# Unit-matrix multiplications in the waits of TensorE, in the feed-forward tail of a two-layer kernel

**Profiler page.** One profiled execution on the slowest core, in us unless ns is written; L12 is line 12 of the kernel. 1 busy time (PEld: TensorE's weight loads), 2 busy tenths in 40 slices (PEclk: granted clock), 3 DMA queues, 4 the chain that ended last, 5 costly groups with the idle time before them and its releaser, 6 DMA issues.

```text
span 840.8 us, 17402 instructions
## 1 busy us (share of the span) xinstructions
PE 713.0 (85%) x6973; PEld 279.8 (33%) x6973; DVE 686.0 (82%) x1183; ACT 579.0 (69%) x1129; POOL 140.4 (17%) x279
## 2 busy tenths in 40 slices
PE   4968899999999878887588999999999999997286
PEld 4523334433443344433231222222222222234265
DVE  5598797779778656996769999999999999875864
ACT  1242777777777758777434899999999899886260
POOL 6223000000000233431531000000000000023140
PEclk9875999999999998999766999999999999999588
DMA  8690011101100000003630010101101000000001
GB/s 281 194 272 28 4 42 40 42 4 41 41 5 3 2 1 1 0 2 112 151 126 27 3 40 3 40 3 41 32 11 41 2 3 4 2 3 2 1 1 50
DMA packets 25548, 35.66 MB, mean 42 GB/s; under 512 B 5705, under 2 KB 12580, under 8 KB 25124
## 3 DMA queue, kind: packets, MB, share of 16 engines
q1 hardware_dynamic: 25468, 34.55, 14.9%
HBM read 20.52 MB, written 14.02 MB: 41 GB/s over the span
## 4 chain that ended last, share of the span: by engine, by line
PE 46%; DVE 36%; ACT 8%; issue 5%; POOL 3%; DMA 1%; SPq 0%; POOLq 0%; DVEq 0%; ACTq 0%
PE ps L1489 16%; DVE nmax L1110 13%; PE ps L1458 10%; DVE nmax_far L1110 10%; PE ps L1429 6%; ACT probs L834 4%; PE ps L1398 2%; DVE nmax_far L1113 2%; POOL rstd L566 1%; ACT OS L823 1%; DVE bn L997 1%; DMA X<-x_in 1%; PE ps L1734 1%; PE ps L1471 1%; PE ps L1513 1%
## 5 line engine op out<-in xcount | busy, mean ns | idle before, releaser
L834 ACT ACTIVATE probs<-ps 128x512 f32<-128x512 f32 (+1 forms) x832 | 438.0, 579 | 118.3 <-PE ps L1458 65.1
L1110 DVE TENSOR_REDUCE nmax<-ps 128x2 f32<-128x1024 f32 (+1 forms) x224 | 266.1, 1200 | 14.8 <-PE ps L1429 9.8
L1489 PE MATMUL ps<-probs,Vx 128*9 128x256 f32 x3328 | 250.7, 377 | 9.7 <-ACT OS L823 7.6
L1110 DVE TENSOR_REDUCE nmax_far<-ps 128x2 f32<-128x1024 f32 (+1 forms) x160 | 190.6, 1191 | 9.8 <-PE ps L1429 8.7
L1429 PE MATMUL ps<-TK,TQ 48*128 48x512 bf16 (+3 forms) x896 | 164.8, 380 | 33.8 <-DVE nmax L1110 15.7
L1458 PE MATMUL ps<-TQ,TK 51*128 51x512 bf16 (+3 forms) x896 | 161.7, 369 | 5.7 <-ACT probs L834 1.8
L1458 PEld LDWEIGHTS ps<-TQ,TK 51*128 51x128 bf16 x896 | 41.3, 93 | 167.5 <-ACT probs L834 151.7
L1489 PEld LDWEIGHTS ps<-probs,Vx 128*9 128x9 f32 x3328 | 51.8, 88 | 125.2 <-issue 66.4
L615 POOL TENSOR_TENSOR nmax<-nmax,zeros 128x16 bf16<-128x16 f32 x32 | 7.0, 220 | 467.5 <-DVE nmax L1118 406.3
L1429 PEld LDWEIGHTS ps<-TK,TQ 48*128 48x128 bf16 x896 | 43.1, 95 | 78.7 <-DVE nmax L1110 37.2
L1438 PE MATMUL ps<-half_bf 64*128 64x128 bf16 (+2 forms) x384 | 28.6, 227 | 0.0
(11 more groups left out here) (240 smaller groups left out, 807.3 us busy)
## 6 DMA issues: line engine op xcount, KB each, us to landing
stack<-arena SPq DMA_DIRECT2D x8, 768.0 KB, 4.2
TQ<-stack SPq DMA_DIRECT2D x32, 192.0 KB, 3.6
TK<-stack SPq DMA_DIRECT2D x32, 192.0 KB, 4.5
stack<-arena SPq DMA_DIRECT2D x8, 512.0 KB, 4.5
stack<-arena SPq DMA_DIRECT2D x8, 256.0 KB, 2.4
arena<-down_in SPq DMA_DIRECT2D x1, 1536.0 KB, 7.9
X<-x_in SPq DMA_DIRECT2D x2, 512.0 KB, 6.8
TMP<-rope_in SPq DMA_DIRECT2D x1, 1024.0 KB, 11.2
```

Of the source, the lines that this page charges most:

```text
L834: act.activation(probs[:, s % 2, j, 0:width], ps[:, second_bank(L, n, s, j), 0:width], ACT.Exp, scale=SCALE).then_inc(exps, 1)
L1110: dve.tensor_reduce(dst[:, :, pairs[0]], ps[:, at:at + 2, 0:keys], AX.X, ALU.max, negate=True)\
L1489: ins = pe.matmul(ps[32 * j:32 * j + VW, VALUE_BANK, q0:q1], Vx[:, n, kt, j, :], probs[:, s % 2, j, off:off + q1 - q0], start=(first and p ...
```

**Starting point.**

| what | value |
|---|---|
| median of 3 runs | 839.66 us (836.37 to 842.17) |
| the profiled execution's own time | 842.61 us |
| its span | 840.8 us |
| PE, PEld busy | 713.0 us (85%), 279.8 us (33%) |
| DVE busy | 686.0 us (82%) |
| ACT busy | 579.0 us (69%) |
| POOL busy | 140.4 us (17%) |
| chain that ended last | PE 46%, DVE 36%, ACT 8%, issue 5%, POOL 3% |

**Task.**

```python
x = x + _layernorm(_L0_attn_ref(_layernorm(x), ...))   # causal attention, 16 heads of 8
x = x + _layernorm(_L0_ffn_ref(_layernorm(x), ...))    # 8 experts, top 2, and a shared one
x = x + _layernorm(_L1_attn_ref(_layernorm(x), ...))   # full attention, 16 heads of 8
x = x + _layernorm(_L1_ffn_ref(_layernorm(x), ...))

def _L1_ffn_ref(x, w_router, W_qkv, W_out, g1, g2, W1, W2, W3):   # CAP = 64, H = 16, HD = 8
    scores = x @ w_router
    _, idx = jax.lax.top_k(scores, CAP)
    x_sel = jnp.take_along_axis(x, idx[:, :, None], axis=1)
    h = rmsnorm(x_sel, g1)
    qkv = (h @ W_qkv.T).reshape(Bq, CAP, 3, H, HD)
    q, k, v = jnp.moveaxis(qkv, 2, 0)
    att = jnp.einsum('bqhd,bkhd->bhqk', q, k) / math.sqrt(HD)
    att = jax.nn.softmax(jnp.where(mask, -jnp.inf, att), axis=-1)
    o = jnp.einsum('bhqk,bkhd->bqhd', att, v).reshape(Bq, CAP, Dq)
    x_attn = o @ W_out.T
    h2 = rmsnorm(x_sel + x_attn, g2)
    x_ff = jax.nn.silu(h2 @ W1.T) * (h2 @ W2.T) @ W3.T
    x_proc = x_sel + x_attn + x_ff
    return x.at[jnp.arange(Bq)[:, None], idx].set(x_proc)
```

**Patch.** A helper `warm(o, count)` issues `count` bf16 matmuls of the unit matrix with itself, repeated over the width of `o`, into a place of PSUM. `pe_ffn` calls it at eleven points, each ahead of a wait (two of them inside loops: ahead of each of the seven waits of `sum_ahead` and of the three for `gb`): 52 of 256 columns before the row is spread, 5 or 2 of 256 between the sums, 8 of 512 before the gather, 10 of 256 before the mask of the attention, and 4 to 12 of 128 or 256 columns at the later points. No result of them is read.

```diff
--- before.py
+++ after.py
@@ -1379,6 +1379,14 @@
 
         @block.tensor
         def _(pe):
+            def warm(o, count):
+
+                blocks = o.shape[-1] // P
+                for _ in range(count):
+                    pe.matmul(o.rearrange("p (h k) -> p h k", h=blocks), ident_bf[:, :],
+                              ident_bf[:, :].unsqueeze(1).to_broadcast([P, blocks, P]), start=True, stop=True,
+                              skip_group_check=True)
+
             def turn_xn(at, c):
 
                 for t in range(TC):
@@ -1800,7 +1808,7 @@
             turn_y(1, 3)
             project_out(1, 2)
             project_out(1, 3)
-            pe_ffn(pe, sem, bank, ps, FF, XN, ident, ident_bf, ones_bf)
+            pe_ffn(pe, sem, bank, ps, FF, XN, ident, ident_bf, ones_bf, warm)
 
 
 
@@ -2053,10 +2061,11 @@
     ins.then_inc(sem("row_ps"), 1)
 
 
-def sum_ahead(pe, sem, ps, f, ones_bf, b):
+def sum_ahead(pe, sem, ps, f, ones_bf, b, between=lambda j: None):
 
     for j in range(1, KT):
 
+        between(j)
         pe.wait_ge(sem("compared"), KT * b + j)
         for k in range(j):
             ins = pe.matmul(ps[:, SUM_BANK[b], j:j + 1], f["ahead"][k][:, P * (j - k):P * (j - k) + P], ones_bf[:, 0:1],
@@ -2064,7 +2073,9 @@
         ins.then_inc(sem("summed"), 1)
 
 
-def pe_ffn(pe, sem, bank, ps, f, XN, ident, ident_bf, ones_bf):
+def pe_ffn(pe, sem, bank, ps, f, XN, ident, ident_bf, ones_bf, warm):
+    idle, side = bank(0)[:, 2 * P:], bank(1)[:, 2 * P:]
+
     def gather(c):
 
         pe.wait_ge(sem("sel"), c // 2 + 1)
@@ -2090,8 +2101,11 @@
     gather(0)
     gather(1)
     turn_sel(0)
+    warm(idle, 52)
     spread_row(pe, sem, bank, f, ident, 1)
-    sum_ahead(pe, sem, ps, f, ones_bf, 1)
+    sum_ahead(pe, sem, ps, f, ones_bf, 1, lambda j: warm(idle, 5 if j < KT - 2 else 2))
+    pe.wait_ge(sem("selT"), 2)
+    warm(bank(3), 8)
     gather(2)
     gather(3)
 
@@ -2104,6 +2118,7 @@
     pe.wait_ge(sem("selT"), 2)
     for c in (0, 2, 3):
         mask(c)
+    warm(bank(7)[:, 2 * P:], 10)
     pe.wait_ge(sem("rows"), 1)
     pe.transpose(ps[:, 7, 0:P], f["h"], ident[:, :]).then_inc(sem("hT_ps"), 1)
     mask(1)
@@ -2136,18 +2151,24 @@
             ins = pe.matmul(ps[32 * j:32 * j + VW, 0, P * c:P * c + P], f["v"][:, h, :],
                             f["pT"][:, h, :], start=True, stop=True)
     ins.then_inc(sem("oT_ps"), 1)
+    spare = bank(5)[:, 3 * P:]
+    warm(spare, 6)
     pe.wait_ge(sem("ffn_copied"), FFN_COPIES.index("pv") + 1)
     for c in range(4):
         ins = pe.transpose(ps[:, 1, P * c:P * c + P], f["pv"][:, P * c:P * c + P], ident[:, :])
     ins.then_inc(sem("o_ps"), 1)
+    warm(spare, 8)
     pe.wait_ge(sem("o"), 1)
     pe.transpose(ps[:, 2, 0:P], f["o"], ident[:, :]).then_inc(sem("oT_ps"), 1)
+    warm(spare, 4)
     pe.wait_ge(sem("ffn_copied"), FFN_COPIES.index("oT") + 1)
     pe.matmul(ps[:, 3, 0:C], f["oT"], f["woutT"], start=True, stop=True).then_inc(sem("attn_ps"), 1)
     pe.wait_ge(sem("selT"), CHUNKS)
     keep(1)
+    warm(spare, 12)
     pe.wait_ge(sem("rows"), 2)
     pe.transpose(ps[:, 1, 0:P], f["h"], ident[:, :]).then_inc(sem("hT_ps"), 1)
+    warm(spare, 4)
     pe.wait_ge(sem("ffn_copied"), FFN_COPIES.index("hT2") + 1)
     for k in range(FC):
         ins = pe.matmul(ps[:, 0, P * k:P * k + P], f["w1T"][:, P * k:P * k + P], f["hT"], start=True, stop=True)
@@ -2158,10 +2179,12 @@
     keep(2)
     keep(3)
     for k in range(FC):
+        warm(side, 4)
         pe.wait_ge(sem("gb"), k + 1)
         ins = pe.matmul(ps[:, 3, 0:C], f["gb"][:, P * k:P * k + P], f["w3T"][:, k, :], start=(k == 0),
                         stop=(k == FC - 1))
     ins.then_inc(sem("ff_ps"), 1)
+    warm(side, 12)
     pe.wait_ge(sem("xp"), 1)
     for c in range(CHUNKS):
         for t in range(TC):
```

**Effect.** The kernel now needs 0.76% less time.

The changed kernel takes 833.08 us (median of 20 runs, 829.54 to 837.71); the kernel before took 841.59 us in the same comparison (20 runs, 832.47 to 844.15). The ratio is 0.9924, with an interval of 0.9901 to 0.9947: 6.4 us less, between 4.5 and 8.3. Gains in this document are taken from the ratio. The profiled execution took 833.09 us, its span is 831.3 us.

A forecast was written before the change was run, and what follows sets the result against it. Behind the second attention a chain alternating between engines was taken as the bound, its matmuls paid at half clock. Terms 0.96, 1.7, 1.5, 1.0 and 0.6 gave 5.8 us at most; 4.8 remained, so 834.9 us, between 831.5 and 839.5.

The forecast's parts named there:

- Nothing on the chain but clock: Behind the second attention: some 160 added bf16 multiplications fill TensorE's idle time, not the chain's; only the clock behind them moves.
- The strongest way to the other side: Fillers too few to hold the clock overrun their waits by about 1 us in three places, nothing gets faster: 842.5 us.
- Spreading: The eight spreading transposes take 1.02 us at full clock instead of 1.98 at half clock: 0.96 us less.
- W1 and w2: The w1 matmuls need 0.8 us instead of 1.65, the w2 ones alike: 1.5 us together where the chain feels it.
- The single matmuls and the scores between: Single matmuls between the larger steps: 0.6 us less, an estimate.
- The last 32: The 32 matmuls that end the kernel need 4.2 us instead of 5.24: 1.0 us less.
- The whole: All terms together: 5.8 us less at the most, 0.7% of the kernel.
- the 16 matmuls of the gather: The gathering fp32 matmuls need 2.1 us at full clock instead of 3.80: 1.7 us less.
- The discount: Sparse fillers let the clock fall in one or two stretches and are sometimes in the way: 4.8 of 5.8 us remain.

**Why the prediction was right.**

The main cause of the 6.4 us is the clock of TensorE: with fillers of full width in its waits, the granted clock is 1.00 from the end of the attention to the last matmul, where before it was 0.50 in four stretches (782 to 799, 805 to 807, 819 to 823 and 833 to 835 us, the last at 0.51). That made the chain behind the last projection 5.3 us shorter in the two traces. The same 157 fillers cut to eight columns each left the clock and the time where they were (ratio 1.000, 0.9977 to 1.0022). The Trainium skill, in "TensorE: Matmul & The Clock Gate", Part 1, says that "the default state is throttled, and activity releases the throttle", with 1.2 and 2.4 GHz as the two levels. This case's traces agree: in the tail before, TensorE has nothing to do from 776.2 to 784.3 us, and the clock is 1.00 up to 780 and 0.50 from 782 us. No stretch stays at a value between these two.

**The forecast.** 834.9 us, 831.5 to 839.5, and a change within 1% were forecast; 833.08 and 0.76% were measured. That the two times lie so near is in part luck: 834.9 is 4.8 us off a kernel before of 839.66 us (three runs), which took 841.59 us in the comparison, and the gain was not 4.8 but 6.4 us.

**Nothing on the chain but clock.** The forecast said that the fillers fill idle time and remove nothing. In the profile of the changed kernel they delayed nothing that could be seen: the gather starts 10.68 us after the spread's end (781.20 to 791.88), before 10.67 us (786.28 to 796.95), with VectorE's comparisons and the selection behind them ending the wait in both. The 52 wide ones ended 2.39 us ahead of the spread. The strongest way to the other side, fillers too few to hold the clock and overrunning their waits by about 1 us in three places, did not come about. Its price for half clock was too low, too: eight fillers of 512 columns in 2.6 us was scaled from three matmuls in 0.97 us, but the clock rose within those three (0.54 from 799 to 801 us, 1.00 behind). Three such matmuls take 0.81 us at full clock and 1.49 us at half clock, which makes eight about 4.0 us by the same scaling (an estimate). A small overrun was seen once: with only the fillers behind the gather, ten of 256 columns began at half clock and held the next transpose up by some 0.27 us.

**The sum, term by term.** Spreading: 0.96 us forecast, 0.87 won. W1 and w2, the first two weights of the feed-forward: 1.5 forecast, 1.31 won (six w1 matmuls took 0.94 us, not 0.8). The single matmuls and the scores between: 0.6 forecast as an estimate, 0.91 won. The last 32: 1.0 forecast, 1.39 won; the rate was scaled from eight matmuls in 1.06 us, and that time holds once, for every eight, what the last one takes beyond its place in the row; so 32 came out at 4.2 us where they take 3.85 (the further 24 take 0.116 us each, (3.84 - 1.06) / 24). The whole: 5.8 us forecast at the most, 5.31 in the trace, because terms too high by 1.15 us and terms too low by 0.70 partly cancel.

**The term that was mis-sized: the gather.** The 1.7 us set down for the 16 matmuls of the gather were right for TensorE (3.80 to 2.05 us) and too much for the chain, where 0.83 us arrived. VectorE and GpSimd work in order, and ahead of their steps for h stand the moments and roots of the last norm. Before, that work was hidden behind the slow gather: VectorE idled 1.35 us for the gather ahead of its copy, and GpSimd 0.98 us for VectorE ahead of its own step. Now neither waits, and GpSimd starts its step right behind the root of the last moments, 0.88 us earlier than before. The shorter of the two idle times was the limit. With half of the gather's matmuls of the changed kernel left out, another 0.89 us less on TensorE, the next matmul of the chain started 5.33 us after the gather's start instead of 5.34: nothing more was to be won there.

**The discount.** 1.0 us was taken off because the clock was expected to fall in one or two stretches all the same. In the profiled execution of the changed kernel it fell in none, and no filler was in the way; what kept the gain of the chain below 5.8 us was the gather. That 4.8 came near 5.31 is luck to that extent. The thought was right of the executions, though. With only the fillers ahead of the gather, two profiles of one kernel, taken on two chips, differ by 2.4 us over the same work (49.14 and 51.58 us): in one the clock fell before w1 and in the other it didn't. Ten runs of that kernel on one chip went from 832.6 to 840.5 us. With the clock low already at the end of the attention, ahead of any filler, the last projection ran at half clock in two further profiles. The spread of the changed kernel, 829.5 to 837.7 us, goes with it: the five fastest of its 20 runs have a mean clock of 0.952 to 0.954, the five slowest 0.942 to 0.944. The Trainium skill says in "TensorE: Matmul & The Clock Gate", Part 1, that the point at which the clock rises at a kernel's first matmuls varies between runs of the same kernel; the pair of profiles shows such a variation in a later fall, with 1.00 against 0.72 over the same 4 us of work.

**Where the gain sits.** The later fillers alone gave a ratio of 0.9936 (0.9914 to 0.9959), the early ones alone 0.9970 (0.9947 to 0.9994): the larger part lies behind the gather. The two intervals overlap, but the traces of before and after say the same, 1.70 us up to the transpose of h and 3.61 behind it. This is so though the early ones hold two thirds of the filler columns (24,832 of 37,888, by the counts and widths of the diff). What stays open is the about 1 us between 5.3 us in the traces and 6.4 us in the times. The interval covers it. Executions of the kernel before that lose more in the tail than its one profile shows would be one way, which no run here tests. The two profiled spans differ by 9.5 us, but 4.2 of them arose before 500 us, ahead of any filler.

**What to carry to other kernels.**

A tail in which TensorE waits for other engines can pay for its few matmuls at half clock, as here. Multiplications into a free place of PSUM, placed ahead of the waits and short enough to end within them, gave the clock back; they did so at 128 to 512 columns each and not at eight. Size the gain step by step from matmul durations at both levels, and at each step ask which engine ends the wait next: a halved matmul is worth no more than the shortest idle time of the engines behind it (here GpSimd's 0.98 us, where TensorE saved 1.75). Compare times over many runs for such a change, and look in the traces where a difference arises: one kernel went from 829.5 to 837.7 us over 20 runs, and most of the difference between two profiles of one kernel (6.1 of 8.5 us) lay ahead of everything that was changed.

**What the runs showed of the hardware.**

- Whether the clock falls in a sparsely used stretch is not a property of the kernel alone. Two executions of one kernel, on two chips, with 2.23 and then 2.50 us of TensorE busy in the same two windows of 4 us, showed 1.00 and 1.00 in the one and 1.00 and 0.72 in the other.
- The clock also varies where the code is the same and TensorE is fairly busy: between 400 and 460 us its mean was 0.66 in the profile of the kernel before and 0.72 in that of the changed one (44.3 and 43.5 us of TensorE busy), and most of the 4.2 us by which they differ there arose in this stretch.
- Three bf16 matmuls of 512 columns back to back took 0.81 us at full clock and 1.49 us at half clock.
- A filler of 256 columns at full clock costs 112 ns (52 in 5.84 us); cut to eight columns it costs 28 ns (52 in 1.45 us) and did nothing for the clock.
- At full clock 32 f32 instructions of 128 columns back to back took 3.84 us, at a clock that rose on the way 5.23 to 6.34.
